# Gathers and products once per pair of edge tiles, scatter products from a ring of 32 pairs at register addresses, setup inside the first edge stage

## The chip, the cores and the metric

The program runs on one core of one Trainium2 chip. The metric is the device time of one execution, in microseconds; the median of three runs of the kernel before is 4416.26 us.

## The reference

Four layers of a graph network over 2500 nodes and 80000 edges, features 256 wide. The edges come sorted by `dst`. Each layer makes a message per edge and sums the messages by destination node; a residual sum and a layer norm per node follow, and the node's new row is what the next layer's edges gather. Cut to what the edge stages compute:

```python
# layer 0, mean: messages are x[src]
sums = segment_sum(x[src], dst);  aggr = sums / max(counts, 1)
# layer 1, spline: messages are (edge_attr_384 @ W_edge.T + b_edge) * h[src]
aggr = segment_sum(m, dst)
# layer 2, ball: hyperbolic logmap of x[src] at x[dst], times edge_weight
aggr = segment_sum(edge_weight * logmap(x[src], x[dst]), dst)
# layer 3, gate: cat = [x[src], edge_attr_64]
m = (relu(cat @ W1 + b1) @ W2 + b2) * sigmoid(cat @ Wg + bg)
aggr = segment_sum(m, dst)
```

## The kernel before

**Tiles.** Edges are cut into T = 625 tiles of 128, taken G = 2 at a time: NG = 313 pairs. Nodes are cut into W = 20 windows of 128. The sum by node is a matrix product on TensorE (PE): a 128 x 128 one-hot of each edge's place in its window times the 128 edge rows (`segment` in each edge stage); VectorE (DVE) then adds the PSUM result to the window's rows of `k.agg` (`accumulate`, L368). As the edges are sorted, a pair of tiles that crosses from one window to the next is taken twice, once for each window. That makes PAIRS = NG + W - 1 = 332 steps (L29), and in each the whole work is done, gathers and products too. The ball stage rounds up to BALL_PAIRS = 336 (L34).

**Setup** (L111 to L303). It loads nodes and weights, works out for each step its first tile and its window, gathers `dst`, `src` and `edge_weight` of the steps' tiles with 18 indirect DMAs (L223), transposes them on PE (L302) and leaves tables with one column per tile of a step: `k.src_t` (node to gather), `k.rel_t` (place in the window), `k.ew_t`. `k.tile_row` holds each step's tile for SyncE (SP), `k.win_row` words in which one load gives the windows of up to 8 steps. A barrier ends each stage (`phase`, L1850).

**Edge stages.** Every engine runs its own loop over the steps, in order, tied by semaphores. `pairs` (L306) peels the first `slots` steps and loops over the rest, `slots` steps to a body: 8 in the mean stage, 4 (R) in the spline and the gate stage, 24 (RB) in the ball stage. ScalarE (ACT) copies a step's two columns of indices (`set_indices`, L346), GpSimd (POOL) issues one indirect DMA for each of the two tiles (`gather_pair`, L351), DVE makes the one-hots (`one_hots`, L361). `Windows` (L326) gives an engine the window of a step: where `j % WORD` is 0 it loads a word of `win_row` into a register, which is in a body of 4 steps every 4th step; in between it shifts, masks and adds. In straight-line code (steps with a Python number) it loads every time.

- mean (`edges_mean`, L375): PE multiplies one tile's 384 attributes by `k.we` (L459; the result goes to `e_table` in DRAM, used by the spline stage for that tile) and, two steps behind, scatters the gathered rows (L467).
- spline (`edges_spline`, L648): the same product for the other tile (L723), DVE multiplies the gathered rows (L701, L703), PE scatters the messages one step behind (L731).
- ball (`edges_ball`, L942): one-hots transposed on PE (L1187) and copied by ACT (L1024) expand the destination rows (L1195, L1196); dot products on DVE (L1075), small chains per 8 steps, ACT scales rows (L1031), PE scatters 17 steps behind (L1203).
- gate (`edges_gate`, L1542): two products per tile and one more with W2. ACT, per step: stack copy (L1620), relu (L1635), indices (L348), sigmoid (L1639), high part of the last message (L1625). DVE, per step: rest of the stack (L1651), low part (L1663), one-hots (L364), gate sum (L1675), message (L1658), accumulate (L372). PE scatters high and low parts (L1729) two steps behind.

## Time and profile before

| | |
|---|---|
| median of 3 runs | 4416.26 us (4415.63 to 4420.08) |
| the profiled execution: its own time | 4407.12 us |
| its span | 4405.3 us |
| mean granted clock of TensorE | 0.954 |
| busy: PE, weight loads, DVE, ACT, POOL | 87%, 73%, 68%, 37%, 59% of the span |
| DMA | 722.59 MB, mean 164 GB/s |
| gathers on POOL | 664 + 664 + 672 + 664 |

An instruction's row gives its line in the kernel, the tile written and those read, its busy time, and the idle time of its engine just before it with what ended that. `issue` is time in which the engine waited for nothing that the profile shows. Register and semaphore instructions run on an engine's sequencer and don't count as busy; a `q` behind an engine's name marks them. Where DVE's or ACT's next instruction starts before the last one's end, their ends overlap in the pipeline.

### The profile page before, as it was taken

What the parts mean: (1) busy time and instruction counts of PE and PEld (TensorE: products, weight loads), DVE (VectorE), ACT (ScalarE), POOL (GpSimd) and SP (SyncE); (2) the same over time, 40 slices, a digit from 0 to 9 for tenths busy, and PEclk for the clock granted to TensorE, in tenths of its full rate; (3) what the DMA queues carried; (4) which work ended last, traced back from release to release, by engine and by line L of the source; (5) the groups of instructions that cost most, each with busy time, mean ns of one, the idle gap of its engine ahead of it and who ended that gap; (6) DMA issues with size and microseconds to landing.
All of it is one profiled execution on the core that took longest, in us unless ns stands there. A gap on an engine that the chain in (4) does not pass through costs nothing. (4 is left out here: it accounts for less than half of the span.)

```text
span 4405.3 us, 99354 instructions
## 1 busy us (share of the span) xinstructions
PE 3816.6 (87%) x19982; PEld 3210.2 (73%) x19983; DVE 3006.7 (68%) x9989; ACT 1635.9 (37%) x4861; POOL 2617.5 (59%) x2791
## 2 busy tenths in 40 slices
PE   5999999989999999885777777754999999999995
PEld 4777777777777777674566666642999999999994
DVE  4444444456566556686777777776788888888888
ACT  0000000020000000384555555566555555555554
POOL 5777777737777777402777777721554544444543
PEclk7999999999999999996999999987999999999998
DMA  7888888827777777402333333411666666666663
GB/s 203 238 236 234 236 236 234 234 79 233 230 233 232 231 231 232 122 1 62 107 106 106 106 106 106 106 31 53 180 172 172 171 172 172 173 172 172 172 172 96
DMA packets 457430, 722.59 MB, mean 164 GB/s; under 512 B 76597, under 2 KB 347837, under 8 KB 457285
## 3 DMA queue, kind: packets, MB, share of 16 engines
q0 software_dynamic: 149696, 437.90, 36.9%
q1 hardware_dynamic: 259781, 239.79, 17.9%
q10 hardware_dynamic: 47808, 43.54, 2.8%
q14 instruction: 124, 1.02, 0.1%
q8 instruction: 21, 0.34, 0.0%
HBM read 664.35 MB, written 56.57 MB: 164 GB/s over the span
## 5 line engine op out<-in xcount | busy, mean ns | idle before, releaser
L357 POOL DMA_INDIRECT l_rows<-p_table,l_idx x664 | 630.0, 949 | 644.2 <-ACT l_idx L348 540.0
L348 ACT ACTIVATE l_idx<-src_t 128x2 int32 (+1 forms) x1341 | 264.3, 198 | 1524.7 <-DVE l_msg L703 773.1
L357 POOL DMA_INDIRECT l_rows<-x_table,l_idx x672 | 637.4, 949 | 271.0 <-issue 170.6
L357 POOL DMA_INDIRECT l_rows<-h_table,l_idx x664 | 643.6, 969 | 216.4 <-issue 171.8
L357 POOL DMA_INDIRECT l_rows<-in_x,l_idx x664 | 629.1, 948 | 219.4 <-issue 190.4
L364 DVE TENSOR_SCALAR l_hot<-iota,rel_t 128x128 f32<-128x128 f32 (+1 forms) x2672 | 678.6, 303 | 60.5 <-issue 52.6
L372 DVE TENSOR_TENSOR agg<-agg,l_seg 128x257 f32 (+1 forms) x1332 | 553.6, 416 | 177.9 <-issue 126.9
L1718 PE MATMUL l_p_core<-w,l_hidT 128*128 128x256 f32 x2656 | 626.6, 378 | 0.0
L1203 PE MATMUL l_seg<-l_scaled,l_hot 128*128 128x257 f32 x1344 | 390.1, 416 | 205.6 <-DVE agg L372 170.9
L1718 PEld LDWEIGHTS l_p_core<-w,l_hidT 128*128 128x128 f32 x2656 | 502.2, 189 | 66.7
L459 PE MATMUL l_prod<-we,l_attr 128*128 128x256 f32 x1992 | 486.2, 380 | 4.9 <-DMA l_attr<-in_ea 4.9
L723 PE MATMUL l_prod<-we,l_attr 128*128 128x256 f32 x1992 | 486.1, 380 | 0.0
L1203 PEld LDWEIGHTS l_seg<-l_scaled,l_hot 128*128 128x128 f32 x1344 | 243.1, 201 | 275.7 <-issue 127.7
L459 PEld LDWEIGHTS l_prod<-we,l_attr 128*128 128x128 f32 x1992 | 379.0, 190 | 59.3 <-DMA l_attr<-in_ea 5.3
L1639 ACT ACTIVATE l_gate<-l_gsum 128x512 f32<-128x512 f32 x332 | 210.0, 633 | 558.2 <-DVE l_gsum L1675 558.2
L467 PE MATMUL l_seg<-l_rows,l_hot 128*128 128x257 f32 x1328 | 362.7, 395 | 60.6 <-DMA l_rows<-in_x,l_idx 57.0
L442 DVE TENSOR_TENSOR l_made<-l_prod,be 128x256 f32<-128x256 f32 x332 | 140.8, 424 | 388.1 <-PE l_prod L459 387.0
L731 PE MATMUL l_seg<-l_msg,l_hot 128*128 128x256 f32 x1328 | 366.5, 398 | 33.2 <-DVE l_msg L703 29.2
L723 PEld LDWEIGHTS l_prod<-we,l_attr 128*128 128x128 f32 x1992 | 355.6, 191 | 43.5
L467 PEld LDWEIGHTS l_seg<-l_rows,l_hot 128*128 128x128 f32 x1328 | 233.0, 190 | 167.3 <-issue 101.4
L701 DVE TENSOR_TENSOR l_msg<-l_made,l_rows 128x256 f32<-128x256 f32 x332 | 142.9, 430 | 307.2 <-DMA l_rows<-h_table,l_idx 305.0
L731 PEld LDWEIGHTS l_seg<-l_msg,l_hot 128*128 128x128 f32 x1328 | 230.1, 189 | 145.8 <-DVE l_msg L703 82.8
(325 smaller groups left out, 7710.1 us busy)
## 6 DMA issues: line engine op xcount, KB each, us to landing
l_attr<-in_ea SPq DMA_DIRECT2D x664, 192.0 KB
l_attr<-in_ea SPq DMA_DIRECT2D x666, 64.0 KB
e_table<-l_made ACTq DMA_DIRECT2D x332, 128.0 KB
l_made<-e_table SPq DMA_DIRECT2D x332, 128.0 KB
l_rows<-x_table,l_idx POOLq DMA_INDIRECT x672, 2.8
l_rows<-in_x,l_idx POOLq DMA_INDIRECT x664
l_rows<-h_table,l_idx POOLq DMA_INDIRECT x664
l_rows<-p_table,l_idx POOLq DMA_INDIRECT x664
```

The source lines that it names most:

```text
L348: nc.scalar.activation(idx[:, j, :], table_cols(k.src_t, u), ACT.Copy).then_inc(idx_set, 1)
L357: nc.gpsimd.indirect_dma_start(rows[:, j, e, :], None, table, bass.IndirectOffsetOnAxis(idx[:, j, e:e + 1], 0)).then_inc(gathered[j], 16)
L364: last = nc.vector.tensor_scalar(hot[:, j, e, :], k.iota[:, :], col(k.rel_t, u * G + e), None, ALU.is_equal)
L372: nc.vector.tensor_tensor(at(k.agg, w, width), at(k.agg, w, width), seg[:, 0:width], ALU.add).then_inc(added, 1)
L459: last = nc.tensor.matmul(prod[j % BANKS][:, 0:D], attr[:, j, c, :], k.we[:, c, :], start=(c == 0), stop=(c == KC1 - 1))
L467: last = nc.tensor.matmul(seg[j % BANKS][:, 0:AW], hot[:, j, e, :], rows[:, j, e, :], start=(e == 0), stop=(e == G - 1))
L701: nc.vector.tensor_tensor(msg[:, j, 0, :], made[:, j, :], rows[:, j, 0, :], ALU.mult)
L723: last = mm(prod[j][:, 0:D], attr[:, j, c, :], k.we[:, c, :], start=False, stop=(c == KC1 - 1))
L731: last = mm(seg[j][:, 0:D], hot[:, j, e, :], msg[:, j, e, :], start=(e == 0), stop=(e == G - 1))
L1203: last = mm(seg[j % 2][:, 0:AW], hot[:, j, e, :], scaled[:, j % 2, e, :], start=(e == 0), stop=(e == G - 1))
L1639: F(gate[:, b, :, :], gsum[:, b, :, :], ACT.Sigmoid).then_inc(gate_in, 1)
L1718: last = mm(p_core[b][:, e, :], hidT[:, b, c, e, :], k.w2[:, c, :], start=False, stop=(e == G - 1 and c == DC - 1))
```

## The change

Gathers, index copies and products now run over the 313 pairs. Scattering still has 332 steps; step s takes the pair s - w, with w the step's window, so that it lags behind the pair just made by up to 19 pairs. The gathered rows (mean) or messages (spline, gate) are kept in a ring of 32 pairs, and the scatter (mean, spline: the second operand of PE's product; gate: the operand of ACT's high part and of DVE's low part) reads the slot (s - w) & 31 through a register. After the last pair, 19 steps and the lag follow in straight-line code with one-hots, scatter and accumulate alone. The place of an edge in its window is no longer a table: ACT subtracts the window's base from the pair's `dst` in each step (`relate`, one small ACTIVATE with a bias at a register address), so ACT gets a `Windows` of its own in every edge stage, PE one in mean and spline, DVE a second one in gate. The ball stage keeps its 336 whole steps; there ACT reads indices and weights at s - w and makes two more small ACTIVATEs a step. The mean stage's POOL and PE bodies grow from 8 to 32 steps, and its indices are copied four pairs at once, held back by the scatters done. Setup as a stage of its own goes: tables are transposed straight from `src`, `dst` and `edge_weight`, at the start of the mean stage; POOL may gather 12 pairs as soon as `src_p` is there, and ACT issues the loads of nodes and weights before it enters its loop.

The diff, cut to its core:

```diff
-PAIRS = NG + W - 1
+STEPS = NG + W - 1
...
+S = 8
+RING = 32
+BEHIND = W
...
+def pair_of(eng, s, w):
+    p = (w * -1) + s if isinstance(s, int) else s - w
+    return eng.snap(p).with_bounds(min_val=0, max_val=LAST)
+def ring_slot(eng, p):
+    return eng.snap(p & (RING - 1)).with_bounds(min_val=0, max_val=RING - 1)
...
+    nc.scalar.activation(idx[:, j, :], table_cols(k.src_p, u), ACT.Copy).then_inc(idx_set, 1)
...
+def relate(nc, k, rel, slot, p, w, rel_in):
+    nc.scalar.activation(rel[:, slot, :], table_cols(k.dst_p, p), ACT.Identity, bias=col(k.base, w)).then_inc(rel_in, 1)
...
+def indices_ready(pool, idx_set, n, issued):
+    pool.wait_ge(idx_set, n)
     pool.sem_inc(issued, 1)
+def gather_pair(nc, pool, j, idx, rows, table, gathered):
     for e in range(G):
         nc.gpsimd.indirect_dma_start(rows[:, j, e, :], None, table, bass.IndirectOffsetOnAxis(idx[:, j, e:e + 1], 0)
...
+def one_hots(nc, rel, rslot, hot, hslot, iota, hot_ready):
     for e in range(G):
-        last = nc.vector.tensor_scalar(hot[:, j, e, :], k.iota[:, :], col(k.rel_t, u * G + e), None, ALU.is_equal)
+        last = nc.vector.tensor_scalar(hot[:, hslot, e, :], iota[:, :], rel[:, rslot, e:e + 1], None, ALU.is_equal)
...
+                load_tiles(raw[:, 0, :, :], k.src, src_in)
...
                 for u, i, j in pairs(sp, slots=S):
                     wait(sp, multiplied, u + 1 - S)
-                    t = sp.value_load(k.tile_row[0:1, bass.DynSlice(u * G, 1)], min_val=0, max_val=T - G)
-                    sp.dma_start(attr[:, j, :, :], k.ea1[bass.DynSlice(t, 1), :, :, :].rearrange("g p c e -> p (g c) e")
+                    sp.dma_start(attr[:, j, :, :], k.ea1[bass.DynSlice(u * G, 1), :, :, :].rearrange("g p c e -> p (g c) e")
                                  ).then_inc(attr_in[j], 16)
...
                 pool.wait_ge(ones_set, 1)
-                for u, i, j in pairs(pool, slots=S):
-                    gather_pair(nc, pool, u, j, idx, idx_set, issued, rows[:, :, :, 0:D], k.x, gathered)
+                for u, i, j in pairs(pool, slots=RING):
+                    if j % BATCH == 0:
+                        indices_ready(pool, idx_set, i * (RING // BATCH) + j // BATCH + 1, issued)
+                    gather_pair(nc, pool, j, idx, rows[:, :, :, 0:D], k.x, gathered)
...
+                    if not isinstance(b, int):
+                        act.wait_ge(summed, b * BATCH + BATCH - RING + BEHIND)
+                    first = b % (RING // BATCH) * BATCH if isinstance(b, int) else (b * BATCH) & (RING - 1)
+                    if not isinstance(b, int):
+                        first = act.snap(first).with_bounds(min_val=0, max_val=RING - BATCH)
+                    nc.scalar.activation(idx[:, bass.DynSlice(first, BATCH), :].rearrange("p u e -> p (u e)"),
+                                         k.src_p[:, bass.DynSlice(b * (BATCH * G), BATCH * G)], ACT.Copy).then_inc(idx_set, 1)
...
+                def prepare(s, j):
+                    wait(act, hot_ready, s + 1 - S)
+                    w = here(s, j)
+                    relate(nc, k, rel, j, pair_of(act, s, w), w, rel_in)
...
+                act.wait_ge(src_ready, 1)
+                for b in range(EARLY):
+                    indices(b)
+                act.wait_ge(xs_zero, 1)
+                act.dma_start(k.xs[:, 0:W - 1, 0:D], k.x[0:(W - 1) * P, :].rearrange("(w p) f -> p w f", p=P)).then_inc(loaded, 16)
+                act.dma_start(k.xs[0:TAIL, W - 1, 0:D], k.x[(W - 1) * P:N, :]).then_inc(loaded, 16)
+                n = 2 + load_weights(k, act, loaded)
+                act.wait_ge(win_in, 1)
+                act.wait_ge(tables_in, 1)
...
+                    prepare(u, j)
+                    if j % BATCH == 1 and not isinstance(u, int):
+                        indices(i * (S // BATCH) + 1 + j // BATCH)
                     if reached(u, S - 1):
                         store(u - S + 1, (j + 1) % S)
-                for u in range(PAIRS - S + 1, PAIRS):
-                    store(u, u % S)
+                for s in range(NG, STEPS):
+                    prepare(s, s % S)
+                    if s - S + 1 < NG:
+                        store(s - S + 1, (s + 1) % S)
                 for j in range(MADE):
-                    act.wait_ge(stored[j], 16 * (PAIRS // MADE))
+                    act.wait_ge(stored[j], 16 * len(range(j, NG, MADE)))
+                act.wait_ge(loaded, 16 * n)
...
+                for s in range(NG, STEPS):
+                    node_ids(s, s % S)
+                    accumulate(nc, k, dve, s - LAG, there(s, 0), seg[(s - LAG) % BANKS], AW, summed, added)
+                for s in range(STEPS - LAG, STEPS):
+                    accumulate(nc, k, dve, s, there(s + LAG, 0), seg[s % BANKS], AW, summed, added)
...
-                    wait(pe, added, u + 1 - BANKS)
-                    pe.wait_ge(hot_ready, u + 1)
+                def segment(u, s, j, w):
+                    slot = ring_slot(pe, pair_of(pe, s, w))
+                    wait(pe, added, s + 1 - BANKS)
+                    pe.wait_ge(hot_ready, s + 1)
+                    for e in range(G):
+                        last = nc.tensor.matmul(seg[j % BANKS][:, 0:AW], hot[:, j, e, :], rows[:, bass.DynSlice(slot, 1), e, :].rearrange("p o f -> p (o f)"),
+                                                start=(e == 0), stop=(e == G - 1))
+                    last.then_inc(summed, 1)
...
+                for u, i, j in pairs(pe, slots=RING):
+                    products(u, i * (RING // S) + j // S, j % S)
                     if reached(u, AHEAD):
-                        segment(u - AHEAD, i if j >= AHEAD else i - 1, (j - AHEAD) % S)
-                for u in range(PAIRS - AHEAD, PAIRS):
-                    segment(u, u // S, u % S)
+                        arrived(u - AHEAD, i if j >= AHEAD else i - 1, (j - AHEAD) % RING)
+                        segment(u, u - AHEAD, (j - AHEAD) % S, here(u, j))
+                for s in range(NG - AHEAD, STEPS):
+                    if s < NG:
+                        arrived(s, s // RING, s % RING)
...
+                    slot = u % RING if isinstance(u, int) else dve.snap(u & (RING - 1)).with_bounds(min_val=0, max_val=RING - 1)
+                    out = msg[:, bass.DynSlice(slot, 1), :, :]
...
+                    if not isinstance(s, int) or s < NG:
...
+                        last = mm(seg[j][:, 0:D], hot[:, j, e, :], msg[:, bass.DynSlice(slot, 1), e, :].rearrange("p o f -> p (o f)"),
+                                  start=(e == 0), stop=(e == G - 1))
...
                     wait(act, scaled_in, u * G + (1 - RB) * G)
-                    set_indices(nc, k, idx, u, j, idx_set)
+                    p = pair_of(act, u, w)
+                    nc.scalar.activation(weight[:, j // HB, j % HB, :], table_cols(k.ew_p, p), ACT.Copy)
+                    nc.scalar.activation(idx[:, j, :], table_cols(k.src_p, p), ACT.Copy).then_inc(idx_set, 1)
+                    wait(act, hot_ready, u + 1 - S)
+                    relate(nc, k, rel, j % S, p, w, rel_in)
...
+                        dve.wait_ge(idx_set, h * HB + HB)
+                        link(V.tensor_tensor(f(g), f(g), f(weight), ALU.mult))
...
+                here = Windows(k, act, -1)
+                def prepare(s, j, w):
+                    wait(act, hot_ready, s + 1 - R)
+                    relate(nc, k, rel, j, pair_of(act, s, w), w, rel_in)
...
+                chosen = Windows(k, act, 1)
+                def split_high(s, b, w):
+                    slot = ring_slot(act, pair_of(act, s, w))
+                    if not isinstance(s, int) or s < NG:
+                        act.wait_ge(msg_ready, s + 1)
+                    wait(act, summed, s - 1)
+                    F(high[:, b, :, :], msg[:, bass.DynSlice(slot, 1), :, :].rearrange("p o g f -> p (o g) f"), ACT.Copy).then_inc(high_in, 1)
...
+                    prepare(u + 1, (j + 1) % R, here(u, j))
...
+                        split_high(u - 1, 1 - b, chosen(u, j))
+                for s in range(NG - 1, STEPS):
+                    if s + 2 < STEPS:
+                        prepare(s + 2, (s + 2) % R, here(s + 1, 0))
+                    split_high(s, s % 2, chosen(s + 1, 0))
...
+                chosen = Windows(k, dve, 2)
                 def message(u, b):
+                    slot = u % RING if isinstance(u, int) else dve.snap(u & (RING - 1)).with_bounds(min_val=0, max_val=RING - 1)
...
+                def split_low(s, b, w):
+                    slot = ring_slot(dve, pair_of(dve, s, w))
+                    dve.wait_ge(high_in, s + 1)
+                    wait(dve, summed, s - 1)
+                    V.tensor_tensor(low[:, b, :, :], msg[:, bass.DynSlice(slot, 1), :, :].rearrange("p o g f -> p (o g) f"),
+                                    high[:, b, :, :].bitcast(FP32), ALU.subtract).then_inc(low_in, 1)
+                def node_ids(s, j):
+                    dve.wait_ge(rel_in, s + 1)
+                    one_hots(nc, rel, j, hot, j, k.iota, hot_ready)
...
+                        split_low(u - 2, b, chosen(u, j))
+                    node_ids(u, j)
...
+                message(NG - 1, (NG - 1) % 2)
+                for s in range(NG - 2, STEPS):
+                    if s + 2 < STEPS:
+                        node_ids(s + 2, (s + 2) % R)
+                    split_low(s, s % 2, chosen(s + 2, 0))
+                    accumulate(nc, k, dve, s - 1, there(s + 2, 0), seg[(s - 1) % 2], D, summed, added)
+                accumulate(nc, k, dve, STEPS - 1, there(STEPS + 2, 0), seg[(STEPS - 1) % 2], D, summed, added)
```

## Rows read from the trace of the kernel before

**Rows 1.** Busy table by stretch: PE, PEld, DVE, ACT, POOL; then granted clock, DMA share, GB/s.

```profile
10.00:15.00 5.00, 5.00 (x11) 2.78 (x10) 0.00 (x0) 0.00 (x0) 0.00 (x0) 1.00 1.10 329
...
50.00:60.00 10.00, 4.37 (x15) 2.51 (x15) 3.91 (x18) 0.60 (x1) 0.00 (x0) 0.50 0.00 0
...
200.00:400.00 200.00, 185.43 (x800) 146.53 (x799) 97.06 (x321) 16.27 (x80) 151.25 (x161) 1.00 0.82 236
...
990.00:1400.00 410.00, 394.38 (x1776) 314.36 (x1775) 247.63 (x806) 32.72 (x161) 311.89 (x323) 1.00 0.79 232
...
2100.00:2900.00 800.00, 595.16 (x3173) 485.82 (x3171) 613.29 (x3505) 459.32 (x1746) 601.19 (x634) 0.95 0.40 106
...
3500.00:4000.00 500.00, 500.00 (x3281) 466.93 (x3281) 407.84 (x918) 278.00 (x656) 249.47 (x264) 1.00 0.62 172
```

**Rows 2.** Groups of instructions, mean stage, 200 to 800 us.

```profile
L357 POOL DMA_INDIRECT l_rows<-in_x,l_idx x480 | 455.0, 948 | 146.2 <-issue 138.9 <-ACT l_idx L348 7.3
```

**Rows 3.** The tile `l_rows`: durations ns min/median/max, first and last start.

```profile
L357 POOL DMA_INDIRECT l_rows<-x_table,l_idx x672: 942/946/1024, 2052.2 to 2893.1; - x168
...
L357 POOL DMA_INDIRECT l_rows<-in_x,l_idx x664: 942/946/1016, 61.7 to 891.9; - x166
L357 POOL DMA_INDIRECT l_rows<-h_table,l_idx x664: 942/946/1198, 976.0 to 1820.7; - x166
```

**Rows 4.** Waits, gate stage, 3300 to 4200 us: total us, times, longest.

```profile
ACT l_gate L1639 <- DVE l_gsum L1675: 394.6, 236, 1.7
...
DVE agg L372 <- issue: 18.0, 59, 0.3
```

**Rows 5.** Timeline, gate stage: start us, us, engine, line; idle before it.

```profile
3503.16 0.68 DVE L1675 TENSOR_TENSOR l_gsum<-l_p_gate,l_rows 128x512 f32<-128x512 f32 x1
...
3503.76 0.67 DVE L1658 TENSOR_TENSOR l_msg<-l_p_core,l_gate 128x512 f32<-128x512 f32 x1
...
3503.88 0.64 ACT L1639 ACTIVATE l_gate<-l_gsum 128x512 f32<-128x512 f32 x1 [1.67 <-DVE l_gsum L1675]
...
3504.47 0.63 ACT L1625 ACTIVATE l_high<-l_msg 128x512 fp32r<-128x512 f32 x1
...
3505.01 0.40 ACT L1620 ACTIVATE l_stack<-l_attr 128x256 fp32r<-128x256 f32 x1
...
3505.44 0.42 DVE L1651 TENSOR_TENSOR l_stack<-l_attr,l_stack 64x256 fp32r<-64x256 f32 x1 [0.67 <-ACT l_stack L1620]
...
3505.79 0.19 ACT L348 ACTIVATE l_idx<-src_t 128x2 int32 x1
3505.89 0.69 DVE L1663 TENSOR_TENSOR l_low<-l_msg,l_high 128x512 fp32r<-128x512 f32 x1
3506.50 0.52 DVE L364 TENSOR_SCALAR l_hot<-iota,rel_t 128x128 fp32r<-128x128 f32 x2
...
3506.94 0.68 DVE L1675 TENSOR_TENSOR l_gsum<-l_p_gate,l_rows 128x512 f32<-128x512 f32 x1
```

**Rows 6.** Timeline, setup.

```profile
7.47 1.68 DVE L242 TENSOR_SCALAR passed<-step_row,last_pos 104x768 f32<-104x768 f32 x3
...
26.19 1.74 SPq L206 DMA_DIRECT2D b<-in_bg  x1
...
46.42 0.23 DVE L274 CAST conv<-src_s 128x128 f32<-128x128 int32 x1 [16.37 <-DMA ew_s<-in_edge_weight,tcol]
```

**Rows 7.** Timeline, mean stage.

```profile
500.73 1.27 PEld L459 LDWEIGHTS l_prod<-we,l_attr 128*128 128x128 f32 x6
```

**Rows 8.** Timeline, last accumulates of the mean stage.

```profile
891.51 0.42 DVE L372 TENSOR_TENSOR agg<-agg,l_seg 128x257 f32 x1 [0.48 <-DVE agg L372]
```

**Rows 9.** Waits, ball stage, 2200 to 2800 us.

```profile
ACT l_hotT L1024 <- PE l_turn L1187: 236.3, 236, 7.6
...
DVE l_hot L364 <- issue: 43.7, 10, 4.5
```

**Rows 10.** Line 338 (`Windows`), gate stage, 3300 to 4200 us.

```profile
L338 DVEq TENSOR_LOAD <-win_row x59: 300/303/307, 3301.7 to 4186.4; - x59
```

More of the change, by code:

```diff
@@ L108, in col, with constants @@
     return t[:, bass.DynSlice(i, 1)]
-def setup(nc, k, sb, early, sem):
+def constants(k, sb, early):
     k.iota = sb("iota", [P, P], FP32)
@@ L306, in pairs @@
-def pairs(eng, n=PAIRS, slots=R):
+    n = 0
+    for dst, src in weights:
+        eng.dma_start(dst[:, :, :], src.rearrange("(c p) o -> p c o", p=P)).then_inc(loaded, 16)
+        n += 1
+    for kk in range(NB):
+        eng.dma_start(k.wsp[:, kk, :, :], k.spline_t[kk].rearrange("(c p) o -> p c o", p=P)).then_inc(loaded, 16)
+        n += 1
+    for half in range(2):
+        for cols, src in ((slice(0, D), k.w1), (slice(D, 2 * D), k.wg)):
+            eng.dma_start(k.we3[half * DE3:(half + 1) * DE3, cols], src[D:D + DE3, :]).then_inc(loaded, 16)
+            n += 1
@@ L308, in pairs @@
+    for dst, src in biases:
+        eng.dma_start(dst, src[None, :].broadcast_to([P, D])).then_inc(loaded, 16)
+        n += 1
+    return n
+def pairs(eng, n=NG, slots=R):
     for i in rounds(eng, n // slots):
@@ L401, in edges_mean, with by_tile @@
+        full = T // P * P
+        rest = T - full
+        def by_tile(a):
+            return a.rearrange("(t e) -> t e", e=P)
         with nc.Block() as block:
@@ new lines, in _ @@
+                as_float(0).then_inc(conv_in, 1)
+                dve.wait_ge(marks_in, 16)
+                link(V.tensor_scalar(last_win[:, :], dst_tiles[:, :, G * P - 1], 7, None, ALU.logical_shift_right))
+                link(V.tensor_copy(last_pos[:, :], last_win[:, :]))
+                link(V.tensor_tensor(last_pos[:, :], last_pos[:, :], tile_id[:, :], ALU.add))
+                for q in range(QT):
+                    last = V.tensor_scalar(passed[:, q, :], step_row[0:TP, :], last_pos[:, q:q + 1], None, ALU.is_gt)
@@ new lines, in _ @@
+                last.then_inc(passed_in, 1)
+                dve.wait_ge(turned, 1)
+                V.tensor_copy(k.src_p[:, 0:full], prod[0][:, 0:full])
+                V.tensor_copy(k.src_p[:, full:T], prod[1][:, 0:rest]).then_inc(src_ready, 1)
+                V.tensor_scalar(k.base[:, :], base_i[:, :], -1.0, None, ALU.mult)
+                dve.wait_ge(counted, 1)
+                link(V.tensor_tensor(win_f[:, :], step_row[0:1, :], seg[0][0:1, 0:MARKS], ALU.subtract))
+                link(V.tensor_scalar(win_f[:, :], win_f[:, :], float(W - 1), None, ALU.min))
@@ L648, in edges_spline @@
 def edges_spline(nc, k, sb, ps, sem):
+    LAG = 2
     ctx = ExitStack()
@@ L714, in _ @@
+                for s in range(NG, STEPS):
+                    node_ids(s, s % R)
+                    accumulate(nc, k, dve, s - LAG, there(s, 0), seg[(s - LAG) % R], D, summed, added)
+                for s in range(STEPS - LAG, STEPS):
+                    accumulate(nc, k, dve, s, there(s + LAG, 0), seg[s % R], D, summed, added)
             @block.tensor
@@ L1045, in _ @@
                 for u in range(AHEAD):
-                    indices(u, u)
+                    indices(u, u, here(u - AHEAD, 0))
                 copy_hot(0, 0)
```

469 lines of the change are left out of this document (198 added, 271 removed).

## The prediction

> **What bounds the kernel now.** I read the busy table by stretch first [rows 1]. It shows one edge stage after another, with short node stages between: mean (DMA engines at 0.82), spline, ball, gate (PE busy 500 of 500 us). Then the groups of the mean stage [rows 2]: POOL issues 480 gathers in 600 us, each 0.95 us, with 0.30 us of issue after it, so 1.25 us a gather, 2.50 us a pair, and next to nothing of its idle time is a wait for indices (7.3 us). The first and last starts of the gathers [rows 3] give the pace over a whole stage: mean (891.9-61.7)/663 = 1.252 us, spline (1820.7-976.0)/663 = 1.274, ball (2893.1-2052.2)/671 = 1.253. Three of the four edge stages therefore run at POOL's pace. The gate stage doesn't: there 236 gates pass in 900 us [rows 4], 3.81 us a step, and PE never idles.
>
> In the gate stage the timeline [rows 5] shows a second ring nearly as long as PE's step, handed from DVE to ACT and back: gate sum 3503.16, sigmoid 3503.88, high part 3504.47, stack copy 3505.01, stack rest 3505.44, low part 3505.89, one-hots 3506.50, next gate sum 3506.94. That is 3.78 us, and no link of it has slack: the 1.67 us that ACT idles and the 0.67 us that DVE idles are each other's time. PE's 3.81 is ahead by 0.03 us a step only.
>
> **The sum.** 332 steps become 313 pairs plus 19 steps that only scatter. The sum is made against the profiled execution (span 4405.3 us, its own time 4407.1); the median of the runs is 4416.3, 9.1 above, and I carry the difference over. Told from no change is here about 0.2%, 8.8 us.
>
> *Setup inside the mean stage.* Today POOL's first row gather starts at 61.7 us, after 18 setup gathers, transposes and a barrier [rows 3]. After, it needs only src loaded, five transposes and one copy. The like steps are done near 9 us `passed` at 7.47 for 1.68 us [rows 6]; the other end is behind all loads, where today's first conversion stands, 46.4 [rows 6]. I take 10, since src is the first load in the queue. Then 12 pairs run, 12 x 2.5 = 30 us, to 40. The next batch waits for four scatters, and those for ACT, which first issues some 30 loads. On SP the last of these is through at 27.9 us, with DMA full (1.10) [rows 1, 6], so they take some 26 us; behind gathers and attributes I take 33 us, so ACT enters its loop at about 43, and the fourth scatter is done 12 us later (PE starts at 1.2 GHz, clock 0.50 in 50 to 60 us [rows 1]). Idle: 15 us; bounds 0 and 30. Last gather ends at 10+15+626 x 1.252 = 809, today 891.9+0.9: 84 us earlier. The 8 MB of nodes and weights cost nothing more: POOL, not DMA (0.82), sets the pace; at the 329 GB/s of [rows 1] they are 24 us of DMA time, inside the idle bound. PE's 10 passes a pair take 2.1 us 6 of its 10 loads in 1.27 us, [rows 7], so it has 0.4 a step for its new window arithmetic (a load every 8th step).
>
> Then the tail. An accumulate in straight-line code, with its own load of the window, takes 0.90 us [rows 8]: 0.42 of work and 0.48 uncovered. With two one-hots ahead of it the load starts at the second, 0.2 us later: 1.5 us a step (bounds 0.9, PE alone, and 2.2, PE at 1.2 GHz). 19 x 1.5 = 28.5. Term: -84+28.5 = **-55.5** (-75 to -25).
>
> *Spline stage.* 38 gathers fewer, 38 x 1.274 = 48.4, less the same tail, 28.5: **-19.9**. PE is busy 394 of 410 us there [rows 1], so its new arithmetic, once in four steps a load, has little room; it hides while PE waits for the messages. Bounds: -30, and +15 if 0.1 us a step shows.
>
> *Ball stage.* 336 steps and 672 gathers as before; POOL's pace stays. ACT gets two small ACTIVATEs (0.19 each, as that of the indices [rows 5]) and 0.3 to 0.5 us of register work a step. It is busy 459 of 800 us (1.44 a step) and waits 0.98 a step for the turned one-hots (236.3 us in 600) [rows 1, 9]. 0.8 fits under 0.98, just. DVE stands still 4.5 us at each jump of its 24-step loop 43.7 us in 10 times, [rows 9]; ACT's loop grows by half, and if it does likewise that is 13 x 4.5 = 59 us, of which the slack hides most. I take **+10** (-3 to +59).
>
> The Trainium skill (Runtime: NRT & Kernel Launch, Instruction fetch mechanics) says that most engines hold 512 instructions, PE 2048, and that a taken branch out of that window stops for a fetch. By that rule, DVE's 4.5 us agree, and PE's new loop of 32 steps would jump free while ACT's in the ball stage would not, which is the rival below.
>
> *Gate stage.* PE's work a pair is unchanged; the question is the DVE/ACT ring. It gets a second window on both engines: ACT computes the ring slot between the sigmoid and the high part, DVE between the stack rest and the low part. The loop has 4 steps, so each window is loaded every 4th. What such a load costs stands in the trace: behind the message, 0.69 us of work, the accumulate still idles 0.31 18.0 us in 59 times, [rows 4], so the chain of register instructions (one load alone 0.303 [rows 10]) lasts 1.0 us from the issue of the instruction ahead. Behind the stack rest the low part now starts after 0.45: uncovered 0.55. Behind the sigmoid the high part starts after 0.59: uncovered 0.4. (0.55+0.4)/4 = 0.24; in the other three steps the arithmetic replaces that of the one-hots: 0.03. Ring: 3.78+0.24+0.03 = 4.05 us, above PE's 3.81. 313 x 4.05 = 1268 against 332 x 3.81 = 1265: +3. Tail: two loads of a window a step on DVE, 1.0 behind the one-hots and 1.0 behind the low part, plus accumulate and one hot, 0.6: 2.5 us (bounds 1.6, DVE's work alone, and 3.0), 19 x 2.5 = 47.5. Term **+50** (-30 to +115).
>
> Other edits have one answer: no tile_row load on SP (it only waits), the message's slot computed under the gate sum (0.68), `relate` (0.2 us on ACT) inside its 1.67 us of idle: nothing. If the ring lengthens, that idle stays.
>
> Sum: -55.5-19.9+10+50 = -15.4, rounded to 4400 (-0.4%).
>
> **Rivals.**
> *The gate stage's register work is hidden* (20%). For it: both engines idle 0.67 and 1.67 us a step. Against it: the 0.31 us that a load shows today, behind longer work. Then 313 x 3.81+47.5-1265 = -25, and the ball stage at 0: 4316 to 4330, say 4325. The Trainium skill (TensorE: Matmul & The Clock Gate, the array's architectural detail) gives ScalarE and VectorE a queue 8 deep; by that rule the sequencer would be well ahead and this rival would be the forecast. The 0.31 us speak against it.
> *Slower* (22%): the ring shows arithmetic in every step, 0.2 us more on the two engines together, 4.25 us a step: 313 x 0.2 = +63, 4463. It turns the sign: no gain from 4.10 us a step, slower than can be told from no change from 4.13. For it: two more operations and one more wait than the window arithmetic of today; against: the one-hots' own leaves.
> *ACT's loop is refetched in the ball stage and shows* (10%): +49 on the forecast, 4449. For it, DVE's 4.5 us; against, 0.98 us of slack a step.
> *The early start is lost* (8%): POOL idles until the loads are issued and the clock is up, mean term -25: 4430. For it DMA at 1.10 while the weights load.
>
> **The numbers.** The forecast's case has 40%, its own range 4365 to 4430. Of it two thirds are faster by over 0.2% (0.27), a sixth within; the first rival is all faster (0.20); of the others little is. Faster 0.49, same 0.12, slower 0.39. The range reaches to the first rival and over the slower one: 4325 to 4480.
>
> **What would show it.** Right: the first x gather at 8 to 16 us, a gap of POOL of 10 to 25 us after 24 gathers, 626 gathers at 1.25, tails of 1.5 and 2.5 us a step; gate steps near 4.05 with every 4th about 1 us longer, and PE idle before the scatter products. Wrong: gate steps of 3.81 with PE full (first rival), or all steps alike above 4.1 (the slower one); a 4 us gap on ACT at each ball loop; POOL's pace off 1.25, or PE waiting for nothing but its own issue in the mean stage.

## The result, and the profile after

The changed kernel takes 4492.91 us (median of 4 runs, 4489.81 to 4497.6) against 4415.94 us before (median of 4): ratio 1.0181, 95% interval 1.0167 to 1.0195. It is **slower by 1.8%**. The forecast was 4400 (4325 to 4480), so the time lies outside the range and on the other side.

The profiled execution has a span of 4495.8 us, 90.5 above the one of before. Where the time went is read from the gathers' first and last starts, beside [rows 3]:

```profile
L238 POOL DMA_INDIRECT l_rows<-x_table,l_idx x672: 942/946/1012, 1976.4 to 2816.7; - x168
...
L238 POOL DMA_INDIRECT l_rows<-in_x,l_idx x626: 942/946/1451, 11.6 to 817.7; - x157
L238 POOL DMA_INDIRECT l_rows<-h_table,l_idx x626: 942/946/1196, 927.5 to 1716.7; - x157
L238 POOL DMA_INDIRECT l_rows<-p_table,l_idx x626: 940/945/1468, 3008.3 to 4388.0; - x157
```

From the first gather of a stage to the first of the next (and to the end of the span):

| stretch | before | after | difference | predicted |
|---|---|---|---|---|
| setup, mean, nodes (0 to first h gather) | 976.0 | 927.5 | -48.5 | -55.5 |
| spline, nodes | 1076.2 | 1048.9 | -27.3 | -19.9 |
| ball, nodes | 1027.5 | 1031.9 | +4.4 | +10 |
| gate, nodes | 1325.6 | 1487.5 | +161.9 | +50 |

Three terms of the sum are within 8 us. The whole miss is the gate stage. The spline row's 7 us beyond the forecast are not to be read as an effect: in the profiled executions of the runs below that share this spline stage word for word, the stretch lies between 1048.9 and 1063.5. Here is the busy table by stretch, its columns those of [rows 1]:

```profile
200.00:400.00 200.00, 180.71 (x803) 149.62 (x802) 95.96 (x321) 27.82 (x100) 151.27 (x161) 1.00 0.79 236
...
3500.00:4000.00 500.00, 463.49 (x2823) 393.95 (x2824) 344.43 (x791) 266.85 (x678) 215.19 (x226) 1.00 0.52 148
```

In the gate stage PE is busy 463 of 500 us, where it was busy all 500; in the mean stage POOL is busy 151 of 200 us as before, so it still sets the pace there. The waits of the gate stage (total us, times, longest; 3300 to 4200 us, as [rows 4]):

```profile
ACT l_gate L1721 <- DVE l_gsum L1770: 334.2, 203, 2.0
DVE l_stack L1736 <- ACT l_stack L1694: 216.5, 203, 1.1
...
ACT l_high L1703 <- DVE l_msg L1745: 66.1, 187, 0.4
PE l_seg L1826 <- DVE l_low L1752: 60.2, 150, 0.8
DVE l_low L1752 <- issue: 54.7, 102, 0.9
```

203 gates pass in 900 us where 236 did: 4.43 us a step instead of 3.81. Against before, the rows of the high part, of PE's scatter and of the low part are new. Two of them are ahead of an operation of the ring that DVE and ACT hand back and forth: the high part waits 0.35 us (66.1 / 187), put down to the message, and the low part 0.54 us on the mean of 102 times, for nothing but its own issue. The timeline of one step, beside [rows 5]:

```profile
3500.18 0.68 DVE L1770 TENSOR_TENSOR l_gsum<-l_p_gate,l_rows 128x512 f32<-128x512 f32 x1
...
3500.78 0.68 DVE L1745 TENSOR_TENSOR l_msg<-l_p_core,l_gate 128x512 f32 x1
...
3500.90 0.63 ACT L1721 ACTIVATE l_gate<-l_gsum 128x512 f32<-128x512 f32 x1 [1.50 <-DVE l_gsum L1770]
...
3501.86 0.63 ACT L1703 ACTIVATE l_high<-l_msg 128x512 fp32r x1 [0.33 <-DVE l_msg L1745]
...
3502.40 0.40 ACT L1694 ACTIVATE l_stack<-l_attr 128x256 fp32r<-128x256 f32 x1
...
3502.83 0.42 DVE L1736 TENSOR_TENSOR l_stack<-l_attr,l_stack 64x256 fp32r<-64x256 f32 x1 [1.04 <-ACT l_stack L1694]
...
3503.28 0.28 ACT L225 ACTIVATE l_rel<-dst_p,base 128x2 f32 x1
3503.34 0.69 DVE L1752 TENSOR_TENSOR l_low<-l_msg,l_high 128x512 fp32r<-128x512 f32 x1
3503.95 0.48 DVE L245 TENSOR_SCALAR l_hot<-iota,l_rel 128x128 fp32r<-128x128 f32 x2
...
3504.34 0.68 DVE L1770 TENSOR_TENSOR l_gsum<-l_p_gate,l_rows 128x512 f32<-128x512 f32 x1
```

From gate sum to gate sum the step at 3500.18 takes 4.16 us, 0.38 more than the 3.78 of before. The sigmoid follows the gate sum by 0.72 us as before (0.72), but the high part now starts 0.96 behind the sigmoid, where it took 0.59. Stack copy, stack rest and one-hots keep their distances; the low part follows the stack rest 0.06 later and the gate sum the one-hots 0.05 earlier. What stands ahead of the high part is thus nearly the whole of this step's loss, and it is there in every step. The loop has four steps, each with its own register work; here is the distance from start to start of the two links, and the step, each as the median over 3300 to 4200 us (the step as the mean):

| | before | after, the four steps of the loop |
|---|---|---|
| sigmoid to high part | 0.60 (0.72 once in four) | 0.96, 0.96, 0.96, 1.05 |
| stack rest to low part | 0.45 | 0.51, 0.51, 0.63, 1.29 |
| gate sum to gate sum | 3.81 | 4.43 |

On the mean ACT's link is 0.36 us longer and DVE's 0.28; two other links change by -0.04 and +0.02. The new `relate` (3503.28) ends at 3503.56, long before the one-hots need it. What stands ahead of the high part are register instructions (kind, count, ns min/median/max):

```profile
L1703 ACTq ALU_OP  x609: 35/38/46, 3302.5 to 4197.4; - x153
L1703 ACTq FUSED_REGOPS  x355: 45/51/51, 3302.7 to 4197.5; - x178
L1703 ACT ACTIVATE l_high<-l_msg x203: 632/633/637, 3302.8 to 4197.6; 128x512 fp32r x102
```

That is 4.7 of them for each high part (964 for 203), each 0.04 to 0.05 us. One high part's order in the records of ACT's sequencer, the message having ended at 3501.464:

```
3501.496 0.038 ACTq ALU_OP  (waits for the message)
3501.560 0.038 ACTq ALU_OP
3501.625 0.045 ACTq FUSED_REGOPS
3501.700 0.035 ACTq ALU_OP
3501.762 0.051 ACTq FUSED_REGOPS
3501.860 0.634 ACT  ACTIVATE l_high<-l_msg
```

The wait for the message sits on the first register instruction, not on the ACTIVATE. The sequencer, which in these records goes through its instructions in order, starts the arithmetic only when the message is there, although it uses nothing of it. With gaps the five take 0.36 us. On DVE the same kind of arithmetic (five instructions from 3502.913) also stands behind a wait, for the high part; but the high part had ended at 3502.49, and the stack rest (3502.83, 0.42 us) still runs meanwhile, so that it costs 0.06 us.

At the start of the mean stage POOL pauses for 23.4 us behind its 24th gather, which starts at 41.04; ACT issues loads from 10.4 to 51.8 (one of them for 10.8 us) and enters its loop then:

```profile
65.40 0.94 POOL L238 DMA_INDIRECT l_rows<-in_x,l_idx  x1 [23.41 <-ACT l_idx L349]
```

```profile
10.92 10.81 ACTq L367 DMA_DIRECT2D xs<-in_x  x1
...
51.35 0.45 ACTq L160 DMA_DIRECT2D b<-in_bg  x1
52.88 0.30 ACT L225 ACTIVATE l_rel<-dst_p,base 128x2 f32 x1 [42.07 <-issue]
```

### The profile page after: what moved, and what is told of

Same layout as the page of the kernel before. It is cut to its first block and busy times, and to the rows that moved or that the text cites. A ratio compares the mean times of both kernels' runs of the same rounds, so it can differ in the third digit from the quotient of the medians.

```text
span 4495.8 us, 106209 instructions
## 1 busy us (share of the span) xinstructions
PE 3785.6 (84%) x19291; PEld 3102.9 (69%) x19292; DVE 2926.5 (65%) x9837; ACT 1952.7 (43%) x6192; POOL 2481.2 (55%) x2659
## 5 line engine op out<-in xcount | busy, mean ns | idle before, releaser
L245 DVE TENSOR_SCALAR l_hot<-iota,l_rel 128x128 f32<-128x128 f32 (+1 forms) x2672 | 668.4, 301 | 81.7 <-ACT l_rel L225 54.3
L238 POOL DMA_INDIRECT l_rows<-in_x,l_idx x626 | 593.5, 948 | 223.3 <-issue 195.6
L238 POOL DMA_INDIRECT l_rows<-h_table,l_idx x626 | 599.7, 958 | 204.4 <-issue 164.3
L225 ACT ACTIVATE l_rel<-dst_p,base 128x2 f32 x1338 | 392.2, 293 | 432.5 <-issue 283.8
L485 PE MATMUL l_prod<-we,l_attr 128*128 128x256 f32 x1878 | 459.0, 381 | 4.6 <-DVE ew_p L431 4.6
L778 PE MATMUL l_prod<-we,l_attr 128*128 128x256 f32 x1878 | 457.7, 380 | 0.0
L493 PE MATMUL l_seg<-l_rows,l_hot 128*128 x1328 | 356.7, 391 | 91.3 <-DVE l_hot L245 49.9
L485 PEld LDWEIGHTS l_prod<-we,l_attr 128*128 128x128 f32 x1878 | 357.6, 190 | 56.2 <-issue 4.9
L788 PE MATMUL l_seg<-l_msg,l_hot 128*128 x1328 | 364.5, 397 | 34.9 <-issue 18.3
L219 ACT ACTIVATE l_idx<-src_p 128x2 int32 (+1 forms) x628 | 124.0, 198 | 553.9 <-DVE l_msg L754 552.5
L778 PEld LDWEIGHTS l_prod<-we,l_attr 128*128 128x128 f32 x1878 | 335.2, 190 | 41.0
L1736 DVE TENSOR_TENSOR l_stack<-l_attr,l_stack 64x256 fp32r<-64x256 f32 x313 | 132.6, 423 | 339.8 <-ACT l_stack L1694 339.8
```

The source lines that it names most:

```text
L225: nc.scalar.activation(rel[:, slot, :], table_cols(k.dst_p, p), ACT.Identity, bias=col(k.base, w)).then_inc(rel_in, 1)
L238: nc.gpsimd.indirect_dma_start(rows[:, j, e, :], None, table, bass.IndirectOffsetOnAxis(idx[:, j, e:e + 1], 0)).then_inc(gathered[j], 16)
L245: last = nc.vector.tensor_scalar(hot[:, hslot, e, :], iota[:, :], rel[:, rslot, e:e + 1], None, ALU.is_equal)
L485: last = nc.tensor.matmul(prod[j % BANKS][:, 0:D], attr[:, j, c, :], k.we[:, c, :], start=(c == 0), stop=(c == KC1 - 1))
L493: last = nc.tensor.matmul(seg[j % BANKS][:, 0:AW], hot[:, j, e, :], rows[:, bass.DynSlice(slot, 1), e, :].rearrange("p o f -> p (o f)"), s ...
L778: last = mm(prod[j][:, 0:D], attr[:, j, c, :], k.we[:, c, :], start=False, stop=(c == KC1 - 1))
```

## The experiments

Theory A: register work stands in the ring that DVE and ACT hand back and forth, and makes it the bound. B: the new small operation on ACT, or the one-hots' wait for it. C: operands at register addresses are slow in themselves. Steps a stretch are counted by the gates or high parts in 3300 to 4200 us.

**Both windows early.**

```diff
+                    if reached(u, 1):
+                        slot = ring_slot(act, pair_of(act, u - 1, chosen(u, j)))
                     act.wait_ge(gsum_in, u + 1)
...
+                    if reached(u, 2):
+                        slot = ring_slot(dve, pair_of(dve, u - 2, chosen(u, j)))
                     if not isinstance(u, int) or u + 1 < NG:
                         stack_low(u + 1, (j + 1) % R)
```

> The window and the ring slot of the high part (ACT) and of the low part (DVE) are computed ahead of a wait in which the engine idles today: on ACT before the wait for the gate sum, on DVE before the wait for the stack. Theory A (these register instructions stand in the ring DVE, ACT, DVE, 0.33 us on ACT and 0.1 to 0.2 us on DVE in each step, 0.9 us more in the step that loads the window): the gate stage goes back to PE's pace, 3.8 to 3.9 us a step instead of 4.43, so 313 x 0.55 to 0.6 = 170 to 190 us less than the changed kernel's 4493: 4300 to 4325. Theory B (the new small operation on ACT, relate, and the wait of the one-hots for it lengthen the step): nothing changes, 4493 within 10. Theory C (messages read from and written to a ring at register addresses are slow in themselves, or cost PE): nothing changes, 4493 within 10.

Measured: 4439.89 us, ratio 1.0045 (1.0027 to 1.0063), 53 us less than the changed kernel; 4.21 us a step. Neither A's number nor B's. The waits and the high part's line tell why:

```profile
ACT l_high L1702 <- DVE l_msg L1746: 68.5, 205, 0.3
...
DVE l_low L1752 <- issue: 11.2, 54, 0.2
```

```profile
L1702 ACTq ALU_OP  x642: 35/38/46, 3300.1 to 4196.4; - x161
L1702 ACTq FUSED_REGOPS  x375: 51/51/52, 3300.3 to 4196.4; - x188
L1702 ACT ACTIVATE l_high<-l_msg x214: 632/633/636, 3300.5 to 4196.5; 128x512 fp32r x107
```

The low part's wait went from 54.7 to 11.2 us: DVE's load of the window is now early. The high part still waits 0.33 us each time behind 4.7 register instructions. The edit had moved only the load: the shifts and masks are put where the value is used, wherever the kernel's text computes it. DVE's records show the same: its five instructions still stand between the stack rest and the low part, and the link from the one to the other is 0.51 to 0.63 in all four steps, without the 1.29. So what the run tests is the load alone: 54.7 - 11.2 us in some 205 steps, 0.21 us a step, nearly all of the 4.43 to 4.21. It is the 0.83 us that one step in four had shown.

**ACT's window early, alone.** The first half of that diff.

> Only ACT's slot is computed early; DVE's stays between the stack rest and the low part. Theory A: ACT's share of the ring goes, 0.33 us in each step and hardly more in the one with the load, so about 313 x 0.33 = 103 us less than the changed kernel, 4390, with DVE's gap of 0.1 to 0.2 us, and 0.86 in every 4th step, left in place. If instead the two engines' register work overlaps each other, less than 50 us goes: 4445 or more. Theories B and C: 4493 within 10.

Measured: 4503.75 us, ratio 1.0196 (1.017 to 1.0222), not told from the changed kernel's; 204 gates, 4.41 us. The wait ahead of the high part is unchanged (66.5 us in 199 times). For the arithmetic this run says nothing, for the same reason; it shows that ACT's load cost next to nothing (0.09 us in one step of four, 1.05 against 0.96), and that the 53 us were DVE's.

**The slot computed twice.**

```diff
                     slot = ring_slot(act, pair_of(act, s, w))
+                    if not isinstance(s, int):
+                        slot = ring_slot(act, pair_of(act, s, s - slot))
```

> In the loop of the gate stage ACT computes the slot twice, the second chain from the first one's result (the same value), ahead of the high part: four to five more register instructions of 0.04 to 0.05 us with gaps of 0.03 us. Theory A: the ring is longer by about 0.33 us a step, 309 x 0.33 = +100 us: 4590. Theories B and C, or a ring that isn't the bound: within 10 us of 4493.

Measured: 4555.24 us, ratio 1.0307 (1.0283 to 1.0332): +62 us, not +100. The high part's line:

```profile
L1705 ACTq ALU_OP  x784: 35/36/46, 3303.4 to 4196.5; - x196
L1705 ACTq FUSED_REGOPS  x539: 45/51/70, 3303.6 to 4196.5; - x180
L1705 ACT ACTIVATE l_high<-l_msg x197: 630/632/637, 3299.5 to 4196.6; 128x512 fp32r x197
```

6.7 register instructions for each high part instead of 4.7: the added chain came out as two, not four or five. Its wait grew from 0.35 to 0.50 us (95.7 us in 191 times). Two for 0.15 us are 0.075 us each, and 4.7 of these are 0.35, the gap seen. The gate stage alone, from its first gather to the end of the span, grew by 44.8 us (1487.5 to 1532.3), which is 0.14 us a step; another 13.5 of the 60.3 us between the two spans stand in the spline stage, which the edit doesn't touch. So register work in this place shows in full. The run can't say that B or C add nothing to it; the next one can.

**Slots held in a register.** As the first, and the slot is moved to a register of its own there:

```diff
+    def __call__(self, p):
+        self.eng.reg_mov(self.reg, p & (RING - 1))
+        return self.eng.snap(self.reg).with_bounds(min_val=0, max_val=RING - 1)
...
+                        slot = hold(pair_of(act, u - 1, chosen(u, j)))
                     act.wait_ge(gsum_in, u + 1)
```

> As the run with both windows early, but the slot is also moved into a register of its own at that place. In that run's timeline the four register instructions of the slot still stood behind the wait for the message (0.33 us before the high part, unchanged): only the load of the window had moved. Here they stand ahead of the wait, and one instruction that makes the address stays. Theory A (register work in the ring): the gap before the high part falls from 0.33 to about 0.1 us and that before the low part from 0.09 to 0.2 to about 0.05, the step from 4.21 to 3.9 us, 313 x 0.3 = 94 us less than that run's 4440: 4345. Theory B (the ring is longer for another reason, such as relate or the register address of the operand): 4440 within 10.

Measured: 4330.34 us, ratio 0.9797 (0.9779 to 0.9815), 110 us less than the run with the windows alone; 3.88 us a step. `relate` and the operands at register addresses are both still there, so B and C can hold at most what is left over 3.81, 0.07 us. One register instruction is left on the high part's line, and the rows of the high and the low part are gone from the waits:

```profile
L1713 ACTq FUSED_REGOPS  x232: 51/51/56, 3300.7 to 4198.0; - x116
L1713 ACT ACTIVATE l_high<-l_msg x232: 632/634/639, 3300.8 to 4198.1; 128x512 fp32r x116
```

```profile
ACT l_gate L1733 <- DVE l_gsum L1784: 321.7, 232, 1.5
DVE l_stack L1748 <- ACT l_stack L1704: 161.7, 232, 0.8
```

From stack rest to low part it is 0.45 again in all four steps, as before; from sigmoid to high part 0.69, where it was 0.96, and 0.60 before the change. So the instruction that is left behind the message's wait costs 0.09 us.

**Held on ACT alone.** DVE's arithmetic stays ahead of the low part.

> Both windows early, the slot held in a register on ACT only; DVE's arithmetic stays ahead of the low part. ACT's part of the ring was 0.33 us idle a step, DVE's 0.09 to 0.2 us, and both held gave 4.21 to 3.885 us a step. Theory A, the two parts adding up: 0.27 us from ACT, 0.06 from DVE, so 3.94 us a step and 4440 - 313 x 0.27 = 4355. If the parts overlapped, ACT's alone would give much less: over 4400.

Measured: 4351.92 us, ratio 0.9848 (0.9827 to 0.9869), 229 gates, 3.93 us a step. The parts add up: 0.28 us from ACT (4.21 to 3.93), 0.05 from DVE (to 3.88). In the gate stage's own length they are 85.5 and 15.2 us (1417.4, 1331.9, 1316.7).

**The stack copy ahead of the sigmoid.** No register work is taken away here; the ring is opened instead. SP loads one more pair of attributes at the end, for a copy that the loop now takes one pair further ahead.

```diff
-                    if not isinstance(u, int) or u + 1 < NG:
-                        stack_up(u + 1, i + (j + 1) // R, (j + 1) % R)
                     act.wait_ge(hid_made, u + 1)
...
+                    if not isinstance(u, int) or u + 2 < NG:
+                        stack_up(u + 2, i + (j + 2) // R, (j + 2) % R)
                     act.wait_ge(gsum_in, u + 1)
```

> The changed kernel with one reordering on ACT in the gate stage: the stack copy of pair u + 2 is issued before the sigmoid of u, where ACT idles 1.5 us, instead of behind the high part. No register work is taken away. Theory A in its full form (the register work costs because it stands in a ring DVE, ACT, DVE without slack): the ring is cut, since DVE's stack rest no longer waits for what ACT does behind the high part; DVE alone works 3.3 us a step and 0.9 more in every 4th, under PE's 3.81, so the gate stage runs at PE's 3.8 to 3.85 us a step, 313 x 0.6 = 188 us less: 4305. If DVE's or ACT's instruction issue as such were the bound: over 4400.

Measured: 4316.15 us, ratio 0.9764 (0.9748 to 0.9781), 177 us less than the changed kernel. The timeline on ACT, and the busy table for 3300 to 4200 us:

```profile
3503.82 0.63 ACT L1723 ACTIVATE l_gate<-l_gsum 128x512 f32<-128x512 f32 x1 [1.11 <-DVE l_gsum L1772]
3504.80 0.64 ACT L1704 ACTIVATE l_high<-l_msg 128x512 fp32r x1 [0.34 <-DVE l_msg L1747]
...
3506.09 0.41 ACT L1695 ACTIVATE l_stack<-l_attr 128x256 fp32r<-128x256 f32 x1
```

```profile
3300.00:4200.00 900.00, 900.00 (x5868) 836.92 (x5867) 720.75 (x1642) 554.27 (x1406) 456.79 (x470) 1.00 0.61 171
```

The gap of 0.34 us ahead of the high part is still there, as wide as in the changed kernel, and PE is busy all 900 us, at 3.83 us a step ((4222.0-3026.3)/625 x 2). The register instructions cost at most 0.02 us a step once the low part and the stack rest no longer queue for them in one ring.

**The same reordering in the kernel before.**

> The same reordering in the kernel before. Its step is PE's 3.81 us with the ring at 3.78, so the ring is not its bound: within 10 us of the kernel before's own time (ratio 0.998 to 1.002). If it gained more than that, part of the gain of the same edit in the changed kernel would have nothing to do with the change.

Measured: 4417.0 us, ratio 0.9997 (0.9988 to 1.0007). The gain is thus all the undoing of what the change had cost: before, PE set the pace, and opening the ring could give nothing.

**The loads of nodes and weights on SP, behind its loop.** The two loads of nodes move too.

```diff
+                n = 2 + load_weights(k, sp, loaded)
+                sp.wait_ge(loaded, 16 * n)
...
-                n = 2 + load_weights(k, act, loaded)
                 act.wait_ge(win_in, 1)
```

> The 31 loads of nodes and weights move from ACT, ahead of its loop in the mean stage, to SP, behind its loop. Theory A (POOL's gap of 23.4 us after 24 gathers is ACT's time to issue these loads): the gap shrinks to at most 5 us, ACT enters its loop near 27 us instead of 52, and the loads land beside the tail of 19 scatter steps: 18 to 23 us less, 4472. Theory B (the gap is the wait for the tables or for the first scatters at the lower clock): the gap stays at 15 us or more, gain under 8 us. A loss is possible only where the loads land after the tail, up to 15 us: then 4480 to 4495.

Measured: 4474.92 us, ratio 1.0123 (1.0101 to 1.0145), 18 us less; the mean stage's last gather starts at 796.9 instead of 817.7. POOL's pause of 23.4 us behind the 24th gather shrank to 0.9:

```profile
42.74 0.95 POOL L238 DMA_INDIRECT l_rows<-in_x,l_idx  x1 [0.91 <-ACT l_idx L354]
```

**All together**, with one more edit: in the straight-line tails a window is taken from the word that a register holds already, a load every 8th step.

> All together: slots held early, the stack copy ahead of the sigmoid, the weights' loads on SP behind its loop (18 us less when alone), and in the straight-line tails a window taken from the word that is already in a register where that can be. Gate stage at PE's 3.81 us a step: 313 x 3.81 = 1193 us against 4.43 x 313 = 1387, -190; loads -18; tails: 19 steps in each of three stages, 0.2 to 0.5 us less a step, -5 to -25. 4493 - 190 - 18 - 15 = 4270, 0.967 of the kernel before. Where the gate stage is PE's, holding the slots early adds nothing to the reordering.

Measured: 4259.48 us, ratio 0.9639 (0.9622 to 0.9655): 3.6% under the kernel before, the best of all. Gathers and the gate stage:

```profile
L254 POOL DMA_INDIRECT l_rows<-in_x,l_idx x626: 942/946/1447, 11.6 to 794.6; - x157
...
L254 POOL DMA_INDIRECT l_rows<-p_table,l_idx x626: 940/946/1168, 2970.7 to 4158.1; - x157
```

```profile
3500.00:4000.00 500.00, 500.00 (x3280) 466.36 (x3279) 409.49 (x919) 317.19 (x788) 250.72 (x262) 1.00 0.62 172
```

(4158.1-2970.7)/625 is 1.90 us a gather, 3.80 a step, the pace of before. The tail of the mean stage, last gather to last accumulate, went from 31.5 to 25.4 us.

**The same without the held slots and early windows.**

> The version with everything, but without the registers that hold the slots and without the early windows: the register work stands where the change put it. If the ring alone made it costly, it is hidden once the ring is cut: gate step 3.81 to 3.84 us as PE's, total within 10 us of the version with everything (4259): 4255 to 4270. If it costs in itself: 0.3 us a step more, 4350.

Measured: 4277.89 us, ratio 0.9667 (0.965 to 0.9685), against 0.9639 with them. That is 8 us above the end of what "nothing" allowed and far from the 4350 of the other side. The two ratios are 0.0028 apart, some 12 us, and their intervals just touch. Both versions gather at 1.90 us in the gate stage ((4175.3-2987.9)/625 here). In the profiled executions, 20.4 us apart, the gate stage to the end of the span differs by 3.2 us only (1288.8 against 1285.6); 15.7 us stand in the spline stage (1055.7 against 1040.0), whose code is the same in both. So with the ring open the register work is hidden but for about 3 us. The rest is no larger than what executions of one spline code differ by elsewhere (1048.9 to 1063.5); why they differ stays open.

The stages of the profiled executions side by side, from first gather to first gather, and for the gate stage to the end of the span. The gate step is 900 us over the gates in them, in the last three rows twice the gathers' pace:

| | spline | gate | gate step |
|---|---|---|---|
| before | 1076.2 | 1325.6 | 3.81 |
| changed | 1048.9 | 1487.5 | 4.43 |
| slot computed twice | 1062.4 | 1532.3 | 4.57 |
| ACT's window early | 1052.7 | 1480.1 | 4.41 |
| both windows early | 1055.2 | 1417.4 | 4.21 |
| held on ACT alone | 1050.0 | 1331.9 | 3.93 |
| held on both | 1052.0 | 1316.7 | 3.88 |
| stack copy ahead | 1063.5 | 1301.4 | 3.83 |
| all together | 1040.0 | 1285.6 | 3.80 |
| all, without held slots | 1055.7 | 1288.8 | 3.80 |

## Why the prediction was wrong, step by step

**The step that failed** is the ring in the gate stage, in the steps that don't load a window: "in the other three steps the arithmetic replaces that of the one-hots: 0.03". That holds for DVE at most, where the one-hots' arithmetic had been: there these steps cost 0.06 to 0.18 us. On ACT nothing is replaced. In the records of before, no register instruction stands between sigmoid and high part, only one wait; the prediction put ACT's new arithmetic at nothing there without a reason. Measured: 0.36 us in each step, because the wait for the message stands before it, so it starts when the message is there.

The two window loads were priced each on its own. On ACT the step with the load was set at 0.4 and measured 0.45, little above the other steps. On DVE it was set at 0.55 and measured 0.84 (1.29 against 0.45), since the load's chain and the slot's arithmetic follow each other there. Over four steps that makes 0.36 on ACT and 0.28 on DVE, less 0.02 in the other links: in all 0.62 us a step over 3.81, or 0.65 over the 3.78 of the sum, where 0.27 stood.

313 x (4.43-4.05) = +119. The tail was 7 shorter than forecast: from the first gather to the last accumulate the stage has 1443.9 us (to 4452.2), 57 more than 313 steps, where before had 1281.8, 17 more than its 332 steps; so the tail is 40 us, not 47.5. Together these are the 112 us between +50 and +161.9. The stage even went over its bound of +115, for which the prediction gives no working; it lies near where the slower rival's +63 on top of +50 does.

**The slower rival** had the mechanism (arithmetic in every step, turn at 4.13 us a step) and half its size: 4.25 forecast, 4.43 measured. It got 22% because "the one-hots' own leaves" was held against it. That arithmetic had not been in the way: in the records of before it stands at 3505.544 and 3505.675, while the stack rest (3505.44, 0.42 us) runs. Its leaving had little to give back.

**The rival that hides the work** (4325, 20%): wrong for this kernel, though its place in the trace is real. ACT idles 1.50 us ahead of the sigmoid and DVE 1.04 ahead of the stack rest, and the arithmetic that is put there costs nothing; with the one instruction left behind the wait, 0.07 us a step remain. The Trainium skill (TensorE: Matmul & The Clock Gate, the array's architectural detail) gives ScalarE and VectorE a queue 8 deep. In the sequencer's records above, the register instructions come behind a semaphore wait, so no room in the queue helps: there is nothing to run ahead with.

**Setup inside the mean stage**, -55.5, measured -48.5. The last gather starts 74.2 us earlier, where 84 was set, and from it to the first gather of the spline stage it is 25.7 us longer, where the tail was set at 28.5. First gather at 11.6 (10 set); POOL's pause 23.4 us, 23.1 above its usual 0.30 between gathers, where 15 was set within bounds of 0 and 30: ACT issues until 51.8, where 43 was set: one load's issue alone took 10.8 us (at 10.92), which had taken SP 3.96 us in the setup of before. The run with the loads on SP shows that these issues are the pause. From last gather to last accumulate 31.5 us, of which the tail is 1.28 us a step once it runs (1.5 set), and the way out of the loop the rest.

**Spline stage**, -19.9, measured -27.3: (1716.7-927.5)/625 = 1.263 us a gather against 1.274 makes 7 us, all of the difference to the forecast. But the other profiled executions with the same spline code have 1.271 to 1.278, so these 7 us are luck and nothing that the change is shown to do. None of them is slower than before by the 0.1 us a step of the upper bound: PE had room for its window arithmetic.

**Ball stage**, +10, measured +4.4; POOL's pace is (2816.7-1976.4)/671 = 1.252 us. The waits, beside [rows 9]:

```profile
ACT l_scaled L1096 <- issue: 23.8, 9, 2.7
DVE l_hot L245 <- ACT l_rel L225: 23.4, 7, 3.5
...
DVE l_hot L245 <- PE l_seg L1271: 6.7, 2, 3.4
...
DVE l_hot L245 <- issue: 3.3, 1, 3.3
```

ACT's longer loop now stops, as the rival said: 9 waits of 2.6 us in 600 us. The rows of the loop's jump (its branch, then the first instruction of the next body; 2200 to 2800 us) show where:

```profile
L56 ACTq COMPARE_BRANCH  x10: 45/45/45, 2217.0 to 2758.0; - x10
...
L56 ACTq FUSED_REGOPS  x10: 61/61/61, 2219.7 to 2760.7; - x10
...
L56 DVEq COMPARE_BRANCH  x10: 63/63/63, 2220.1 to 2761.3; - x10
L56 DVEq FUSED_REGOPS  x10: 70/70/70, 2223.7 to 2764.7; - x10
```

From the branch to the next body's first instruction ACT's sequencer takes 2.5 to 2.9 us, where it took 0.24 before. DVE's still stops at each of its ten jumps too, for 3.3 to 3.6 us, where it was 3.8 to 4.2: the rows put nine of the ten one-hots down to ACT or PE (23.4 and 6.7 us), but the branch shows that it is DVE's own stop. So both loops stop, and the term is small because POOL doesn't wait for either: its waits for indices are 17.4 us in 57 times, 0.3 at most, as before (22.5 in 74). The rival's mechanism was there, its price was not.

The Trainium skill (Runtime: NRT & Kernel Launch, Instruction fetch mechanics) says that a taken branch whose target lies outside the current window of two pages, 512 instructions on most engines, waits for a fetch. The trace agrees in the place of the stops, and the instruction queue in the profile's table of DMA queues carried 187 packets instead of 124. The size of the window can't be read from it: DVE's body has 561 records before and 537 after, but ACT's stops with 390, where it didn't with 237. PE's loop of 32 steps in the mean stage, with over 600 records of its weight loads and register work, jumps in 0.3 us, as the prediction had it by that rule.

**Tail of the gate stage**, 2.5 us a step set, 2.03 measured from accumulate to accumulate where nothing else stands in the way (4429.81 to 4431.84):

```profile
4429.81 0.42 DVE L253 TENSOR_TENSOR agg<-agg,l_seg 128x256 f32 x1 [0.22 <-issue]
...
4431.84 0.42 DVE L253 TENSOR_TENSOR agg<-agg,l_seg 128x256 f32 x1 [0.21 <-issue]
```

## What to carry to other kernels

Register arithmetic is hidden only as far as its engine still works on something while it runs. In this kernel the builder put it at the use, behind that operation's semaphore wait. Where that wait was long over (DVE's low part) five instructions cost 0.06 us; where it was the one that ended last (ACT's high part) they cost 0.36. A shift that looks early in the text isn't early until it is moved to a register of its own. Before register work is added between two engines, ask whether they hand something back and forth in a ring with no slack: 0.3 us in such a ring cost 0.3 us a step here, even where both engines idle 1 us in it. Opening the ring (one copy issued one pair earlier) was worth more than making the added work cheap.

## What the runs showed of the hardware that was not expected

On ACT a register instruction costs 0.07 us of its sequencer's time from start to start (0.035 to 0.051 busy, the rest gap), and five of them in front of an operation show in full if the first stands behind the wait that ends last. And a wait row that names another engine can hide other things: "waited for the message, 0.35 us" was the register work, told only by the register instructions' own line and by the message's end 0.4 us before; and "waited for ACT's `l_rel`, 3.5 us" was DVE's own jump, told by the row of its branch.
